# Wider DMA transposes in the first attention pass, and a third norm transposed by DMA in the second

**Profiler page.** One profiled execution on the slowest core, in us unless ns is written; L12 is line 12 of the kernel. 1 busy time (PEld: TensorE's weight loads), 2 busy tenths in 40 slices (PEclk: granted clock), 3 DMA queues, 4 the chain that ended last, 5 costly groups with the idle time before them and its releaser, 6 DMA issues.

```text
span 1597.9 us, 31136 instructions; the slowest of 8 cores (1548.2 to 1597.9 us)
## 1 busy us (share of the span) xinstructions
PE 1409.7 (88%) x8916; PEld 734.1 (46%) x8916; DVE 911.8 (57%) x1870; ACT 706.9 (44%) x1448; POOL 403.3 (25%) x797
## 2 busy tenths in 40 slices
PE   2678699999999999899898999966999999999994
PEld 1333344444444444344454555543455555555552
DVE  5563334466466541345466777762576777777753
ACT  3564312222222123245555565554556565656541
POOL 0011203322312112111113434462111243334321
PEclk8689899999999999999999999987999999999996
DMA  9989936799999659679999999998899999999952
GB/s 269 301 256 202 187 91 170 176 168 177 186 172 178 150 147 333 194 137 165 169 183 173 188 197 199 188 239 202 150 203 203 201 196 204 197 199 210 184 150 82
DMA packets 491132, 302.59 MB, mean 189 GB/s; under 512 B 420784, under 2 KB 431024, under 8 KB 488656
## 3 DMA queue, kind: packets, MB, share of 16 engines
q1 hardware_dynamic: 436912, 169.11, 59.2%
q0 software_dynamic: 41376, 106.23, 25.3%
q10 hardware_dynamic: 12672, 25.17, 5.5%
HBM read 155.34 MB, written 65.60 MB: 138 GB/s over the span
## 4 chain that ended last, share of the span: by engine, by line
PE 48%; SPq 17%; DMA 12%; issue 9%; ACT 7%; DVE 6%; POOL 0%; ACTq 0%; DVEq 0%; POOLq 0%
PE ps_all L555 27%; SPq L1921 16%; PE ps_all L821 8%; DMA work<-work 6%; PE ps_all L748 3%; PE ps_all L712 2%; PE ps_all L659 2%; ACT work L1559 2%; DMA work<-xu 2%; PE ps_all L492 2%; ACT work L1475 1%; DVE stat L932 1%; PE ps_all L855 1%; DMA w<-wv 1%; ACT work L1507 1%
## 5 line engine op out<-in xcount | busy, mean ns | idle before, releaser
L555 PE MATMUL ps_all<-w,work 128*128 128x512 bf16 x2304 | 523.5, 386 | 7.9 <-ACT work L1307 3.7
L1143 DVE TENSOR_REDUCE nm<-ps_all 128x1 f32<-128x1024 f32 (+7 forms) x288 | 292.7, 1017 | 155.4 <-PE ps_all L723 137.8
L555 PEld LDWEIGHTS ps_all<-w,work 128*128 128x128 bf16 x2304 | 227.0, 99 | 287.4 <-issue 32.7
L1475 ACT ACTIVATE work<-ps_all,nm 128x1024 bf16<-128x1024 f32 (+7 forms) x226 | 216.6, 958 | 206.0 <-DVE nm L1143 183.8
L821 PE MATMUL ps_all<-w,work 128*128 128x512 bf16 x1152 | 281.8, 382 | 15.2 <-DMA work<-work 9.6
L659 PE MATMUL ps_all<-w,work 128*128 128x512 bf16 x1152 | 277.7, 386 | 4.1 <-ACT work L1316 2.5
L748 PE MATMUL ps_all<-w,work 128*128 128x128 bf16 x1856 | 138.3, 221 | 37.4 <-POOL work L1769 19.3
L659 PEld LDWEIGHTS ps_all<-w,work 128*128 128x128 bf16 x1152 | 108.2, 99 | 120.9 <-issue 13.5
L821 PEld LDWEIGHTS ps_all<-w,work 128*128 128x128 bf16 x1152 | 106.2, 98 | 122.6 <-issue 23.6
L712 PE MATMUL ps_all<-w,work 128*128 128x512 bf16 (+3 forms) x520 | 139.4, 346 | 16.8 <-ACT work L1559 13.8
L748 PEld LDWEIGHTS ps_all<-w,work 128*128 128x128 bf16 x1856 | 119.4, 99 | 73.7 <-issue 44.3
(11 more groups left out here) (103 smaller groups left out, 1482.3 us busy)
## 6 DMA issues: line engine op xcount, KB each, us to landing
tab<-x_ext SPq DMA_DIRECT2D x72, 256.0 KB, 5.1
y<-work POOLq DMA_DIRECT2D x72, 256.0 KB, 4.6
xu<-x_ext SPq DMA_DIRECT2D x15, 1024.0 KB, 6.8
xu<-wq SPq DMA_DIRECT2D x13, 1024.0 KB, 9.0
w<-wk ACTq DMA_DIRECT2D x12, 1024.0 KB, 10.0
w<-wv ACTq DMA_DIRECT2D x12, 1024.0 KB, 9.0
unT_s<-work POOLq DMA_DIRECT2D x18, 512.0 KB, 5.6
kT_s<-work POOLq DMA_DIRECT2D x72, 128.0 KB, 2.8
```

Of the source, the lines that this page charges most:

```text
L555: i = e.matmul(K.bank(kv_bank(r)), K.unT[t % G][:, c * 128:(c + 1) * 128], K.w(w, qd, c), start=(c == 0), stop=(c == NCH - 1))
L1143: e.reduce_max(K.nm[:, n % 4:n % 4 + 1], reg[:, 0:128 * len(kv)], axis=AX, negate=True).then_inc(S.a_max, 1)
L1475: e.activation(p[:, 0:w], K.ps[:, (n % 2) * 1024:(n % 2) * 1024 + w], AF.Exp, bias=K.nm[:, n % 4:n % 4 + 1], accum_out=K.sums[:, n % 16:n ...
```

**Timings so far.**

| what | value |
|---|---|
| time, median of 3 runs | 1592.22 us (1584.68 to 1733.75) |
| profiled execution, span of its slowest core, core 0 | 1597.9 us |
| spans of the even cores (0, 2, 4, 6) | 1597.9, 1572.2, 1589.6, 1570.8 us |
| spans of the odd cores (1, 3, 5, 7) | 1548.2, 1550.2, 1549.8, 1552.8 us |
| busy over the span: PE, VectorE, ScalarE, GpSimd | 88%, 57%, 44%, 25% |
| 900 to 1000 us (first pass, full tiles): PE busy, PE clock, DMA share | 94.88 us, 1.00, 1.02 |
| 1374 to 1514 us (second pass, full tiles): PE, VectorE, ScalarE busy | 131.88, 105.05, 84.56 us |
| the same stretch: PE clock, DMA share, rate | 1.00, 1.04, 196 GB/s |
| transposes in SyncE's queue (line 1921): count, median on the queue | 510, 1.23 us |
| the same, issue to landing: least, median, most | 2.3, 4.6, 20.4 us |
| 256 KB loads by SyncE and stores by GpSimd, issue to landing | 5.1 and 4.6 us |

**Computes.**

```python
x = hidden_states                                   # (4, 4096, 2048), f32
x = x + 0.5 * ffn(layernorm(x))
x = x + attn(layernorm(x))                          # 16 heads of 128, causal, window of 1024, rotary
x = x + 0.5 * ffn(layernorm(x))

def attn(u):
    q, k, v = heads(u @ wq), heads(u @ wk), heads(u @ wv)
    q, k = rotary(q), rotary(k)
    p = softmax(where(valid, q @ k.T * 128 ** -0.5, min))
    return merge(p @ v) @ wo

def ffn(u):                                         # 8 experts of rank 16, 2048 wide
    w = top2_normalized(softmax(u @ gate_w.T))
    h = einsum('td,erd->ter', u, lora_A)
    return einsum('ter,te,eor->to', h, w, lora_B) * 2.0
```

**Patch.** In the first pass q is transposed in two DMAs of 1024 columns instead of four of 512, the head outputs of a tile in one instead of two, through double buffers of 1024 columns; their stores to DRAM are one DMA each instead of two. In the second pass the normed rows are transposed by one DMA of 2048 columns in SyncE's queue (two of 1024 for the last tile) in place of the matmuls and copies; the gate and the transposed coefficients go to the upper half of bank 4, whose lower half holds two far score tiles instead of four. The multiplications with wo are split anew, and the stores of the last two tiles are issued by SyncE instead of GpSimd.

```diff
@@ first pass, SyncE @@
-def sp_q(e, K, R, i, qd):
+def sp_q(e, K, R, i, x):
-    e.wait_ge(S.rope, 4 * R.NT + 4 * i + qd + 1)
-    if qd >= 2:
+    e.wait_ge(S.rope, 4 * R.NT + 4 * i + 2 * x + 2)
+    if x == 1:
         if i >= 1:
-            e.wait_ge(K.st_q[qd - 2], 16 * i)
-        sp_t(e, K.q2T[qd - 2], K.q_sb[qd], 4, K.t_q[qd])
+            e.wait_ge(S.st_q, 16 * i)
+        sp_t(e, K.q2T, K.q_two[1], 8, K.t_q[1])
     else:
         if i >= 2:
             e.wait_ge(S.s_mm, 8 * (i - 1))
-        sp_t(e, K.qT[i % 2][:, qd * 512:(qd + 1) * 512], K.q_sb[qd], 4, K.t_q[qd])
+        sp_t(e, K.qT[i % 2], K.q_two[0], 8, K.t_q[0])
-def sp_o1(e, K, quad):
-    e.wait_ge(S.av_ev, quad + 1)
-    if quad >= 2:
-        e.wait_ge(K.st_o[quad % 2], 16 * (quad // 2))
-    sp_t(e, K.o1T[quad % 2], K.o_sb[quad % 3], 4, K.o_t[quad % 3])
+def sp_o1(e, K, t):
+    e.wait_ge(S.av_ev, 2 * t + 2)
+    if t >= 1:
+        e.wait_ge(S.st_o, 16 * t)
+    sp_t(e, K.o1T, K.o1[t % 2], 8, K.o_p[t % 2])
 def sp_phase_b1(e, K, R):
             if h == 0 and a >= 1:
-                sp_q(e, K, R, a, 3)
-                sp_o1(e, K, 2 * a - 2)
+                sp_q(e, K, R, a, 1)
-            if h in (2, 4, 6) and q:
-                sp_q(e, K, R, a + 1, h // 2 - 1)
+            if h == 4 and q:
+                sp_q(e, K, R, a + 1, 0)
             if h == 3 and a >= 1:
-                sp_o1(e, K, 2 * a - 1)
+                sp_o1(e, K, a - 1)
@@ second pass, SyncE @@
+def sp_x3(e, K, R, j):
+    e.wait_ge(S.g_mm, R.NT + j)
+    if j < R.NQ - 1:
+        e.wait_ge(S.x3_ap, j + 1)
+        sp_t(e, K.x3T, K.x3, NCH, S.t_x3)
+    else:
+        e.wait_ge(S.x3_apd, 1)
+        sp_t(e, K.x3T[:, 1024:2048], K.x3[:, 1024:2048], 8, S.t_x3)
+        e.wait_ge(S.x3_ap, j + 1)
+        sp_t(e, K.x3T[:, 0:1024], K.x3[:, 0:1024], 8, S.t_x3)
 def sp_phase_b2(e, K, R):
+            if h == 7 and o2:
+                sp_x3(e, K, R, i - 2)
             if att:
                 sp_p(e, K, R, a, h)
...
+            if h == 7 and i == R.NQ + 1:
+                for s in range(4):
+                    sp_st_y(e, K, R, R.NQ - 2, s)
+    for s in range(4):
+        sp_st_y(e, K, R, R.NQ - 1, s)
@@ second pass, TensorE @@
 def pe_scores(e, K, R, a, h):
-    if j >= 0 and h in (1, 2):
-        e.wait_ge(S.x3_ev, 2 * j + h)
-    if j >= 0 and h == 3:
-        e.wait_ge(S.g_cp, j + 1)
...
     if full:
+        if j >= 0 and h == 4:
+            e.wait_ge(S.g_cp, j + 1)
-        x = e.matmul(K.bank(4, (n % 4) * 128, (n % 4) * 128 + 128), q,
+        x = e.matmul(K.far(n), q,
-def pe_x3(e, K, R, j, x, n):
-    e.wait_ge(S.x3_ap, j + 1)
...
-        m = e.matmul(region(K, n + 1)[:, c * 128:(c + 1) * 128],
-                     K.x3[:, (8 * x + c) * 128:(8 * x + c + 1) * 128], K.id_sb[:],
-                     start=True, stop=True)
+def far_read(e, K, R, a, h):
+    done = masked(R, min(a, 2 * R.NQ))
+    if a < 2 * R.NQ and tile_of(R, a)[3]:
+        done += h + 1
+    if done:
+        e.wait_ge(K.S.a_sel, done)
+def pe_gate_b(e, K, R, j, h):
+    far_read(e, K, R, R.NQ + 3 + j, h)
+    e.wait_ge(S.t_x3, 16 * (j + 1) if j < R.NQ - 1 else 16 * (j + 2))
+    if j >= 1:
+        e.wait_ge(S.c_ev, R.NT + j)
     for c in range(NCH):
-        i = e.matmul(out, K.x3T[:, c * 128:(c + 1) * 128],
+        i = e.matmul(K.gate(0, GAW), K.x3T[:, c * 128:(c + 1) * 128],
-O_STEPS = ((0, 9, 14), (14, 14, 16), (0, 2, 9), (9, 11, 16), (0, 2, 9), (9, 11, 16))
+O_SPLIT = (11, 13, 11)
 def pe_phase_b2(e, K, R):
-            if f3 and h < 2:
-                pe_x3(e, K, R, i - 3, h, n)
-            if f3 and h == 2:
-                pe_gate_b(e, K, R, i - 3, n)
+            if h == 3 and f3:
+                pe_gate_b(e, K, R, i - 3, h)
@@ second pass, ScalarE @@
-def act_x3(e, K, R, j, x, n):
-    e.wait_ge(S.x3_mm, 2 * j + x + 1)
-    e.activation(K.x3T[:, x * 1024:(x + 1) * 1024], region(K, n + 1), AF.Copy).then_inc(S.x3_ev, 1)
```

More of the change, by code:

```diff
@@ L93 @@
     "st_c", "st_un0", "st_un1", "st_un2", "st_un3", "st_un4",
-    "st_q0", "st_q1", "st_o0", "st_o1", "st_y0", "st_y1",
-    "x_mm", "x_ev", "t_xn", "t_un", "t_k0", "t_k1", "t_k2", "t_q0", "t_q1", "t_q2", "t_q3",
+    "st_q", "st_o", "st_y0", "st_y1", "st_yl",
+    "x_mm", "x_ev", "t_xn", "t_un", "t_k0", "t_k1", "t_k2", "t_q0", "t_q1",
     "t_p0", "t_p1", "t_p2", "t_p3", "t_p4", "t_r0", "t_r1", "t_r2",
-    "o_t0", "o_t1", "o_t2",
+    "o_p0", "o_p1", "o_t0", "o_t1", "o_t2",
     "p_mm5", "p_mm6", "p_ev5", "p_ev6",
-    "ln_st", "ln_ag", "ln_var", "ln_as", "ln_rstd", "ln_nm", "ln_ap", "x3_ap", "x3_mm", "x3_ev", "x3_apd", "x3_evd",
+    "ln_st", "ln_ag", "ln_var", "ln_as", "ln_rstd", "ln_nm", "ln_ap", "x3_ap", "x3_apd", "t_x3",
     "g_mm", "g_cp", "g_dv", "g_top", "g_ex", "g_pm", "g_ch", "c_mm", "c_ev", "y_mm", "y_add",
@@ L179, in __init__ @@
         self.wqs = [self.xu[0][:], self.xu[1][:], v(12288, 4096).bitcast(F32)]
-        self.q2T = [v(7936 + 512 * j, 512) for j in range(2)]
-        self.o1T = [v(8960 + 512 * j, 512) for j in range(2)]
+        self.q2T = v(7936, 1024)
+        self.o1T = v(8960, 1024)
+        self.o1 = [self.xu[1][:, 1024 + 512 * j:1536 + 512 * j].bitcast(BF16) for j in range(2)]
         self.ys = [v(7936 + 1024 * j, 1024).bitcast(F32) for j in range(2)]
@@ L188, in __init__ @@
         self.q_sb = [v(16384 + 512 * j, 512) for j in range(4)]
+        self.q_two = [v(16384 + 1024 * j, 1024) for j in range(2)]
         self.x3 = v(16384, 2048)
@@ L229, in __init__ @@
         self.st_y = (S.st_y0, S.st_y1)
-        self.st_q = (S.st_q0, S.st_q1)
         self.ld_qs = (S.ld_qs0, S.ld_qs1)
         self.ld_os = (S.ld_os0, S.ld_os1)
-        self.st_o = (S.st_o0, S.st_o1)
+        self.o_p = (S.o_p0, S.o_p1)
         self.o_t = (S.o_t0, S.o_t1, S.o_t2)
         self.t_k = (S.t_k0, S.t_k1, S.t_k2)
-        self.t_q = (S.t_q0, S.t_q1, S.t_q2, S.t_q3)
+        self.t_q = (S.t_q0, S.t_q1)
         self.t_p = (S.t_p0, S.t_p1, S.t_p2, S.t_p3, S.t_p4)
@@ L253, in bank, with far, gate @@
         return self.ps[:, b * 512 + c0:b * 512 + c1]
+    def far(self, n):
+        return self.bank(4, (n % 2) * 128, (n % 2) * 128 + 128)
+    def gate(self, c0, c1):
+        return self.bank(4, 256 + c0, 256 + c1)
     def keys(self, beside, m, n, h):
@@ L466, in p_landed, with pair_left, o_left @@
         e.wait_ge(sem, 16 * (k + 1))
-def o_left(e, K, quad):
-    e.wait_ge(K.o_t[quad % 3], 16 * (quad // 3 + 1))
+def pair_left(e, K, t):
+    e.wait_ge(K.o_p[t % 2], 16 * (t // 2 + 1))
+def o_left(e, K, R, quad):
+    k = quad - 2 * R.NQ
+    e.wait_ge(K.o_t[k % 3], 16 * (k // 3 + 1))
 def pe_gate(e, K, F, bank, xnT):
@@ L662, in pe_q @@
         m.then_inc(S.q_mm, 1)
[L665 to L671, removed]
 def pe_scores(e, K, R, a, h):
@@ L688, in pe_scores @@
         if ph == 0:
-            e.wait_ge(S.t_q0, 16 * (a + 1))
+            e.wait_ge(K.t_q[0], 16 * (a + 1))
         else:
             e.wait_ge(K.ld_qs[(a - R.NQ) % 2], 16 * ((a - R.NQ) // 2 + 1))
-    if h == 4 and ph == 0:
-        e.wait_ge(S.t_q1, 16 * (a + 1))
     if n >= 2:
         e.wait_ge(S.a_exp, n - 1)
-    j = a - R.NQ - 3
-    if j >= 0 and h in (1, 2):
-        e.wait_ge(S.x3_ev, 2 * j + h)
-    if j >= 0 and h == 3:
-        e.wait_ge(S.g_cp, j + 1)
-    if j >= 0 and h == 7:
-        e.wait_ge(S.c_ev, R.NT + j + 1)
     q = K.qT[a % 2][:, h * 128:(h + 1) * 128]
@@ L715, in pe_scores @@
     if full:
+        j = a - R.NQ - 3
+        if j >= 0 and h == 4:
+            e.wait_ge(S.g_cp, j + 1)
+        if j >= 0 and h == 7:
+            e.wait_ge(S.c_ev, R.NT + j + 1)
         if masked(R, a) + h >= 1:
             e.wait_ge(S.a_sel, masked(R, a) + h)
-        x = e.matmul(K.bank(4, (n % 4) * 128, (n % 4) * 128 + 128), q,
+        x = e.matmul(K.far(n), q,
                      K.ring_k(base + et - 8, 1, h)[:, 0, :], start=True, stop=True)
@@ L816, in pe_o @@
         e.wait_ge(K.ld_os[i % 2], 16 * (i // 2 + 1))
-        o_left(e, K, quad)
+        o_left(e, K, R, quad)
     for c in range(c0, c1):
         if c == 12 and qd == 0:
-            o_left(e, K, quad + 1)
+            o_left(e, K, R, quad + 1)
         m = e.matmul(K.bank(5 + g % 2), K.oT[i % 2][:, c * 128:(c + 1) * 128],
@@ L827, in pe_o, with pe_c_b @@
                  start=False, stop=True).then_inc(S.o_mm, 1)
-def pe_x3(e, K, R, j, x, n):
-    S = K.S
-    e.wait_ge(S.x3_ap, j + 1)
[L834 to L837, removed]
-        m = e.matmul(region(K, n + 1)[:, c * 128:(c + 1) * 128],
-                     K.x3[:, (8 * x + c) * 128:(8 * x + c + 1) * 128], K.id_sb[:],
-                     start=True, stop=True)
[L841 to L853, removed]
+def far_read(e, K, R, a, h):
[5 more added lines that the diff above has]
+def pe_gate_b(e, K, R, j, h):
+    S = K.S
+    far_read(e, K, R, R.NQ + 3 + j, h)
+    e.wait_ge(S.t_x3, 16 * (j + 1) if j < R.NQ - 1 else 16 * (j + 2))
+    if j >= 1:
+        e.wait_ge(S.c_ev, R.NT + j)
     for c in range(NCH):
```

(124 more changed lines are left out.)

**Predicted.** The prediction took full tiles to be bound by TensorE in both passes. From 1592.2 us it took 10 (first pass) and 27.6 (second pass), added back 9 (DMA) and 2.5 (tail): 1566 us, range 1538 to 1597 us.

**Effect.** Slower: a run takes 0.82% more time than it did.

The changed kernel takes 1607.17 us (median of 16 runs) against 1596.84 us of the kernel before (median of 16 runs): a ratio of 1.0082, 95% interval 1.0055 to 1.0109. The ratio leaves out the executions of either kernel in the chip's second, slower state, and the two medians don't. The change makes the kernel slower by some 13 us. That is within 2%, but it is clear of noise, and the gain that was forecast is not there.

What follows compares the result with a forecast made beforehand.

Steps and rivals of the forecast that it cites:

- The transposing matmuls and the scores' wait for their evictions leave TensorE's path: Second pass: sixteen transposing matmuls and the wait for ScalarE's evictions go, 1.84 us a tile, 27.6 us won over fifteen tiles.
- the added DMA work takes back a third: Second pass: a 512 KB transpose per tile in SyncE's queue gives back 9 us, TensorE waiting for no transpose there.
- its own rival: Second pass bound by bytes: 0.5 MB more stretches 28 us tiles to some 30, kernel about 1630 us; slower by over 2%: 0.10.
- Fewer turns in the queue: First pass: fewer transposes in SyncE's queue, same bytes, win a third of TensorE's some 32 us wait, 10 us.
- The tail loses 2.5 us by the last norm's transpose: Tail: matmuls of 1.72 us and eviction of 1.23 us become a DMA transpose, 2 to 3 us lost.
- nothing changes by the stores: Tail: the last stores leave another queue with transfers of like length, 5.1 us against 4.6, counted as nothing.

**Why the prediction was wrong.**

It forecast 1566 us, a gain of 26 us, with a range of 1538 to 1597 us; the kernel took 1607.17 us, 0.8% or some 13 us more than before. For the second pass it forecast a gain of 18.6 us, and the pass lost 11.3 us. The main cause is that the third norm's transpose, put into SyncE's queue, loads DMA engines that had no free time, and that costs the second pass more than TensorE saves. With 15 of its 16 blocks left out, and nothing else altered, 17 tiles of the second pass took 415.2 us instead of 448.3 us, and the kernel 0.9885 of before instead of 1.0082. With the norm put back on TensorE those tiles took 439.8 us, and before the change 437.0 us.

- *The transposing matmuls and the scores' wait for their evictions leave TensorE's path, 1.84 us a tile, 27.6 us.* The mechanism was right. With one block left of sixteen, the pass was 21.8 us shorter than before. The measured stretch holds fourteen of the fifteen tiles, for which the term gives 25.8 us, so it was a little too large.
- *In return the added DMA work takes back a third, 9 us, because TensorE waits for no transpose there.* This is the step that failed. Between the kernel with one block and the changed kernel lie 33.1 us, more than three times the 9. A wait of TensorE that is zero is not slack in the DMA engines: the two queues already took 97% to 105% of the sixteen engines' time in full tiles, and a transpose of 0.5 MB needs some 3.4 us of all sixteen (an estimate, worked out below) in a tile of 26 to 28 us. The work came back by way of other engines: ScalarE's wait for a free buffer of probabilities went from 4.1 to 60.2 us in 224 us on one core, VectorE's last results waited 17.3 us for their stores, and the multiplications with wo 16.2 us for these. The prediction had the full share of 1.04 in hand and its own rival, a second pass bound by bytes, but priced it at 1630 us for the whole and gave it a chance of one in ten. The rival had the right mechanism. Its 2 us a tile are what the transposed bytes cost (33.1 us over 17 tiles, 1.95 us each), but it set nothing against them for the work that had left TensorE, so the price for the whole was too high.
- *Fewer turns in the queue win 10 us of the first pass.* They won nothing: the first pass with three tiles of the second took 458.0 us before and 462.0 us after, within its scatter. The waits for transposed probabilities and masks did vanish (21.8 us on one core). But the first scores of a tile now wait for a transpose, 23.3 us, which must be that of q. Whether the shorter queue ended the old waits, or only TensorE coming later, is not shown. It used to be two transposes, the first issued two heads earlier, and the scores of the first four heads needed only that one. Joined, the transpose leaves when both quarters are ready, and the first score waits for all of it. This reading is by trace and code alone; no kernel with only the halves of q apart was measured. One more wait grew, at the first multiplication with wo between the passes: 7.4 us before, 11.2 us after, as a mean of four cores. Its cause is open. With the norm back on TensorE and the joined transposes kept, the kernel took 1.003 of before (0.998 to 1.008), although the end of the kernel gave 5 us.
- *The tail loses 2.5 us by the last norm's transpose and nothing changes by the stores.* The transpose took 4.2 us from issue to landing in place of 3.1 us, so that loss was about 1 us. The stores, put at nothing, were mis-sized: from the last coefficients to the end 17.1 us became 11.9 us (means of the even cores, each within 0.4 us), and 11.6 to 11.8 us in all three experiments, which kept the stores on SyncE's queue.

**What to carry to other kernels.**

Before moving work from a compute engine to DMA, read the DMA share of that very stretch: at 1.0 the work wasn't free here, whatever the compute engine waited for. It took some 3.4 us of all sixteen DMA engines a tile and lengthened the tile by 1.95 us, where TensorE had spent 0.9 us on it and waited as long. When transfers are joined, ask which consumer needed only the first part, and when: the saved turn can come back as a wait of the first consumer. And a join or a cut moves the moment at which the last byte lands; with an in-order engine behind it, a last piece that was issued only two heads ahead of its use cost 6% of the kernel.

**What the runs showed of the hardware.**

In the stretch of 224 us on core 2 before, the queue with the transposes moved 27.41 MB in 72.6% of the engines' time, which is 27.41 MB / 162.6 us = 169 GB/s; GpSimd's queue, of plain transfers, moved 15.61 MB in 26.5%, 263 GB/s. From before to after the first gained 3.86 MB and 11.6% of 224 us, 26.0 us: 148 GB/s. On cores 0, 4 and 6 the same difference gives 250, 166 and 109 GB/s, and the four together 13.07 MB in 83.6 us, 156 GB/s. By that an estimate for the 0.524 MB of a norm is 3.4 us, by single cores 2.1 to 4.8 us. These are times under load on shared engines. The Trainium skill, page "Advanced Engine Details and Errata", section "X-Bar Transpose (TRN2)", says that "TRN2 transpose DMAs are as fast as regular DMAs". This case's trace doesn't agree: per byte the transposing queue took about 1.6 times as long as the plain one on core 2 (263 / 169), and 1.6 to 1.8 times on the four even cores. The queue of the transposes also holds plain loads, and its packets are smaller, so this is no price of the transpose alone.

The wide transposes of the first pass did save DMA time, though the kernel gained nothing by it. Between 700 and 1040 us the DMA share of the four even cores was 0.98 to 1.02 before, at 180 to 196 GB/s, and 0.92 to 0.98 after, at 184 to 198 GB/s: some 5% less DMA time for a byte. The change also joined the stores of q and of the head outputs there, and no run tells the two apart.

With the four 256 KB stores of the last tile in SyncE's queue, the kernel ended 7.0 to 7.4 us behind VectorE's last result, and with them in GpSimd's 12.1 to 12.7 us, though in the busy middle the same stores by GpSimd landed in 4.6 us by the median and SyncE's loads of that size in 5.1 us. A median of the busy stretch didn't tell the end of the kernel.

TensorE's clock fell with its longer waits in the second pass. The stretch of 224 us on core 2, before, after, and with the norm in four pieces (busy times, then the granted clock, the DMA share and GB/s):

```profile
1290.00:1514.00 224.00, 206.89 (x1598) 118.11 (x1626) 165.50 (x301) 133.15 (x260) 83.27 (x187) 1.00 1.00 194
```

```profile
1290.00:1514.00 224.00, 202.15 (x1482) 113.86 (x1483) 166.85 (x300) 119.46 (x248) 83.46 (x188) 0.96 1.09 212
```

```profile
1290.00:1514.00 224.00, 174.78 (x1228) 103.45 (x1247) 140.82 (x255) 101.84 (x207) 69.72 (x157) 0.91 0.87 178
```

TensorE's granted clock is a mean of its two levels, 2.4 and 1.2 GHz. It was 1.00 with TensorE busy for 206.89 us of the 224 and waits of up to 1.4 us; 0.96 at 202.15 us with waits of up to 3.5 us; and 0.91 at 174.78 us with a wait of up to 8.7 us at the gates. It is not the busy time alone: with one block of the norm transposed, TensorE was busy for 212.61 us on this core, with waits of up to 2.0 us, and the clock was 0.99. After the change it was 1.00 in most of the stretch and fell where TensorE stood still: between 1434 and 1442 us TensorE was busy for 3.08 us, and the clock was 0.65.

Over the four even cores the clock of this stretch was 1.00 before and with the norm back on TensorE, 0.96 to 0.99 after, and 0.98 to 0.99 with one block. By an estimate from these, 2% of 437 us, up to 9 us of the second pass went to the clock in the changed kernel, and nearly as much in the one with a single block, so the 33.1 us between those two are not the clock's.
